# Twelve filling products among the narrow products between convolution and mixing

**Trace summary.** One profiled execution on the slowest core, in us unless ns is written; L12 is line 12 of the kernel. 1 busy time (PEld: TensorE's weight loads), 2 busy tenths in 40 slices (PEclk: granted clock), 3 DMA queues, 4 the chain that ended last, 5 costly groups with the idle time before them and its releaser, 6 DMA issues.

```text
span 8795.0 us, 398344 instructions
## 1 busy us (share of the span) xinstructions
PE 8380.3 (95%) x142786; PEld 5405.2 (61%) x142786; DVE 6972.1 (79%) x23330; ACT 5056.7 (57%) x12674; POOL 867.8 (10%) x3733
## 2 busy tenths in 40 slices
PE   1999999999999999999999999999999999999999
PEld 0384673946749376483855838567394674937648
DVE  6877878878788787888778787787887878878776
ACT  1474563746648465473655747556474664846547
POOL 2101001010010101101000010100101001010010
PEclk9999999999999999999999999999999999999999
DMA  5454454544536445464444545445454453644533
GB/s 156 125 138 132 119 146 116 150 132 123 145 112 161 127 128 141 114 159 127 127 136 117 151 126 139 135 120 149 115 153 129 123 145 111 161 127 128 140 99 95
DMA packets 743449, 1160.39 MB, mean 132 GB/s; under 512 B 108632, under 2 KB 250856, under 8 KB 742968
## 3 DMA queue, kind: packets, MB, share of 16 engines
q1 hardware_dynamic: 743096, 1155.29, 48.3%
HBM read 878.03 MB, written 276.82 MB: 131 GB/s over the span
## 4 chain that ended last, share of the span: by engine, by line
PE 89%; DMA 3%; SPq 2%; issue 2%; DVE 2%; POOL 1%; ACT 0%; DVEq 0%; POOLq 0%; ACTq 0%
PE tps L538 24%; PE tps L456 10%; PE tps L448 10%; PE tps L460 8%; PE tps L453 5%; PE pbf L559 5%; PE pj L559 5%; PE tps L543 4%; PE pbf L554 4%; PE pj L554 3%; PE pj L437 3%; DMA xs<-in_x 1%; SPq L287 1%; PE pbf L562 1%; PE pj L562 1%
## 5 line engine op out<-in xcount | busy, mean ns | idle before, releaser
L538 PE MATMUL tps<-wring,xparts 32*128 32x64 f32 x65536 | 2486.4, 283 | 26.9 <-ACT tcols L688 19.4
L538 PEld LDWEIGHTS tps<-wring,xparts 32*128 32x128 f32 x65536 | 2276.3, 191 | 353.7 <-issue 348.5
L619 ACT ACTIVATE yp<-tps 128x256 f32<-128x256 f32 x1024 | 649.3, 634 | 1856.5 <-PE tps L460 1751.1
L688 ACT ACTIVATE tcols<-tps 128x1024 f32<-128x1024 f32 x1024 | 1049.4, 1025 | 673.7 <-PE tps L543 673.7
L456 PE MATMUL tps<-xs,wc 128*128 128x512 f32 x2048 | 1125.0, 631 | 0.0
L543 PE MATMUL tps<-wring,xparts 32*128 32x64 f16 x49152 | 1111.8, 190 | 0.0
L993 DVE TENSOR_TENSOR acc<-xparts,tr 128x256 f32<-128x256 f32 x1024 | 435.5, 425 | 814.6 <-ACT xparts L642 813.2
L543 PEld LDWEIGHTS tps<-wring,xparts 32*128 32x128 f16 x49152 | 1069.1, 113 | 0.0
L448 PE MATMUL tps<-xs,wc 128*128 128x512 f32 x2048 | 980.2, 601 | 73.3 <-POOL halo L365 72.5
L460 PE MATMUL tps<-xs,wc 128*128 128x512 f32 x2048 | 1044.6, 591 | 0.0
L907 DVE SCALAR_TENSOR_TENSOR junk<-x,tr 128x128 bf16<-128x128 f32 x4096 | 943.2, 285 | 0.0
(11 more groups left out here) (209 smaller groups left out, 12749.7 us busy)
## 6 DMA issues: line engine op xcount, KB each, us to landing
xs<-in_x SPq DMA_DIRECT2D x2048, 256.0 KB, 4.1
out<-halo SPq DMA_DIRECT2D x1024, 256.0 KB
halo<-in_x SPq DMA_DIRECT2D x3072, 64.0 KB, 2.2
wring<-wj_scratch SPq DMA_DIRECT2D x1024, 128.0 KB, 4.1
wj_scratch<-wring SPq DMA_DIRECT2D x64, 128.0 KB, 2.4
x<-in_d_all SPq DMA_DIRECT2D x1, 1152.0 KB
x<-in_e_main SPq DMA_DIRECT2D x1, 576.0 KB
x<-in_e_halo SPq DMA_DIRECT2D x12, 24.0 KB
```

What stands on the lines that cost most here:

```text
L538: last = nc.tensor.matmul(tps[:, W * q + o:W * q + o + 4 * C], xw[rows, v, t, sg, p], wplain[rows, u, t], start=t == 0, stop=False)
L688: nc.scalar.activation(tcols[:, v].rearrange("k m (q n) -> k q m n", q=4), tps[:].rearrange("k (q m n) -> k q m n", q=4, n=2 * C)[:, :, 0: ...
```

**Timings so far.**

| | us |
|---|---|
| median of 3 runs | 8816.49 |
| lowest, highest | 8809.01, 8825.05 |
| the profiled execution | 8796.8 |
| its span | 8795.0 |
| TensorE busy (PE) | 8380.3, 95% |
| VectorE busy (DVE) | 6972.1, 79% |
| ScalarE busy (ACT) | 5056.7, 57% |
| mean granted clock of TensorE | 0.972 |

**Reference program.**

```python
def reference(x, ...):            # x: 16 images, 16 channels, 512 x 512, float32
    # layer 0: group norm, then a 3x3 convolution whose kernel is mixed per image
    x = x + _L0_conv_ref(_gn(x), w_experts, bias, fc_w, fc_b)
    # layer 1: group norm, real FFT, a complex 3x3 convolution of the spectrum, inverse FFT
    x = x + _L1_conv_ref(_gn(x), w_real, w_imag, b_real, b_imag)
    return x
```

```python
X = jnp.fft.rfftn(x, axes=(-2, -1), norm='backward')
Yr = _rconv(Xr, wr) - _rconv(Xi, wi) + b_real[:, None, None]
Yi = _rconv(Xr, wi) + _rconv(Xi, wr) + b_imag[:, None, None]
return jnp.fft.irfftn(lax.complex(Yr, Yi), axes=(-2, -1), norm='backward')
```

**Patch.** A second helper issues the same filling product as `keep_warm`, into the fourth bank of `tps` instead of `pbf`. That bank was last read by VectorE for the last slot of the convolution, and is next written by the first product of the mixing with `start=True`. Four such products stand behind the products of line 494, four behind those of line 502, two behind the wide products of line 515 and two behind those of line 521.

```diff
+            def fill_columns(n):
+
+                for _ in range(n):
+                    nc.tensor.matmul(cps[3], h16[:, 0, 0, 0], h16[:, 0].rearrange("k a b c -> k (a b c)"), start=True,
+                                     stop=True)
+
...
                 last.then_inc(s["g1_jps"], 1)
+                fill_columns(4)
 
                 pe.wait_ge(s["g1_rt"], b + 1)
...
                 last.then_inc(s["g1_aps"], 1)
+                fill_columns(4)
                 pe.wait_ge(s["g1_srz"], b + 1)
                 settle(pe)
...
                 for t in range(3):
                     nc.tensor.matmul(pf[:], fwt[:, t], rf[:, t].rearrange("k a b c -> k (a b c)"),
                                      start=t == 0, stop=False)
+                fill_columns(2)
                 pe.wait_ge(s["g1_bt"], b + 1)
...
                 last.then_inc(s["g1_frows"], 1)
+                fill_columns(2)
                 settle(pe)
```

**Estimate beforehand.** TensorE was taken to bound the kernel where the change acts: 42 us of fillers against 110 saved (130 less 20 of waits) gives -68 us if every fall goes; expecting most, -56 us, 8760 us, range 8715 to 8866.

**Outcome.** Faster: a run takes 0.76% less time than it did.

| | before | after |
|---|---|---|
| median, us | 8820.77 (4 runs) | 8747.84 (4 runs) |
| lowest, highest, us | 8809.01, 8830.62 | 8745.22, 8772.73 |
| ratio, 95% interval | | 0.9924 [0.9902, 0.9946] |
| span of the profiled execution, us | 8795.0 | 8744.6 |
| mean granted clock | 0.972 | 0.983 |

The kernel became faster by 0.76%, about 67 us by the ratio. What moved is the time that TensorE spent at its half clock of 1.2 GHz. By the mean granted clock it was (1 - 0.972) x 2 x 8795 = 492 us before and (1 - 0.983) x 2 x 8744.6 = 297 us after.

The account below looks back on a forecast made before the run.

Parts of the forecast that it names:

- All products on the path, 42 us: Behind the narrow and wide products, all twelve fillers lie on TensorE's path: 0.22 us each, 2.6 us per image, 42 us.
- What half clock costs: After each fall some 18 us at half clock follow; full clock saves about half, 8 us an image, 130 us in all.
- if every fall were prevented: With no clock fall left in any of the 16 images, the sum is 42 - 110 = -68 us.
- most, not all, to be prevented: Of the clock falls in the 16 images, most but not all go: -56 us, 8760 us.
- A row misread: In one passage the clock holds 0.97 until the wide products are through; falls come 5 to 12 us after L494 begins.
- The other side: The mixing's slack start pulls the clock down anyway, later; 42 us paid for nothing, 8862 us; slower by over 0.2%: 0.34.
- The waits for ScalarE, some 20 us: At full clock TensorE would wait for ScalarE's copies, taking roughly 20 us off the 130 us saved.

**Why the prediction was right, and where a step of it missed.**

**The main cause.** The kernel became faster because TensorE spends less time at its half clock of 1.2 GHz at the start of each image's mixing: 92 us behind the 16 passages against 317 us before, worth 113 us, for 42 us of filling products. Before, the clock fell ahead of the mixing in every image and came back only at the mixing's first products back to rows; with the filling it fell ahead of the mixing in 4 images of 16, and in 3 of these it was back when the mixing began. It is the activity of the whole array in these places that does it (rows and columns not told apart), not their length: with the same twelve products on 32 rows and 32 columns of the array, in the same places and of the same length at the full clock, the kernel took 8932.8 us, 1.4% more than before (8806.7), and was at half clock for 498 us behind the passages.

**All products on the path, 42 us.** The prediction put all twelve on TensorE's own chain at 0.22 us each. The trace shows 0.86 and 0.97 us for four and 0.54 us for the two behind the wide products; the last two are hidden in the third image, since the chain there goes through ScalarE. That is 2.4 us of the 2.6. Right, a little high.

**What half clock costs.** It said that about 18 us at half clock follow each fall and that half of that comes back. Before, it was 17 to 31 us behind each passage, 20 on the mean (317 / 16). That half of it comes back fits all four kernels with full or small products to within 12 us.

**The step that failed: "if every fall were prevented", and "most, not all, to be prevented".** Fifteen of 16 passages still have a fall. In 14 of them the clock fell within the mixing instead, in its slack start in 13; in the third image 19 us after the narrow products began, where it had been 6.3 us before. What changed is the length, 3 to 7 us at half clock in thirteen of the sixteen, since the rise comes at the same products as before.

**The size, partly by luck.** The prediction's gain less the waits was 98 us (56 net and 42 paid), and the account shows 113 less 19 us of longer half clock elsewhere, which is 94. The terms were further off than the sum. All half-clock time behind the passages was worth 159 us (317 / 2), where the prediction had 130; the filling took away 71% of it, where the prediction's 98 of 110 us is 89%; the 20 us of waits did not come; and the 19 us elsewhere were in no term.

**A row misread.** The prediction said that in one passage the clock held until the wide products were through, and put the fall 5 to 12 us after the narrow ones began. The windows it used were laid by a fixed period and began 5 us ahead of that passage. By the chain of waits the narrow products began at 1523.63, the fall came at 1529.9, and the wide products then took 5.33 us, all at half clock. A window's row has to be set beside the instructions' own starts before it is read as "before" or "after" one of them.

**The other side.** It was that the slack start of the mixing pulls the clock down all the same, later, for nothing. The first half happened in 14 of 16 passages: in the third image the clock went to half some 2.5 us after TensorE had waited 1.36 us for VectorE's copy there. The second didn't, as it was back to 1.00 after 3.4 us: the half clock that the kernel before had ahead of the mixing and at its start was gone.

**The waits for ScalarE, some 20 us.** TensorE's idle time, span less busy, is 414.7 us before and 403.5 after: a faster clock did not turn into more waiting.

The Trainium skill, page "TensorE: Matmul & The Clock Gate", section "Part 1: The HAM clock gate", says that activity is what releases the throttle. By that rule the kernel with one-column float32 products in place of each filling product should lose the gain, and it did: 9121.9 us. The section "HAM oscillation — how this bites in real kernels" of that page of the Trainium skill warns of gaps in which TensorE is idle. The falls in this case are not all of that kind, and the measurement decides: with the small products the clock fell in a stretch in which TensorE was busy for 6.00 of 6.00 us, behind one with 5.91 of 6.00.

**Which places do what.** The eight products in the first two places alone gave 0.9960 of the time before, and 9 of 16 passages then had no fall ahead of the mixing. The four in the last two alone gave 0.9974; all 16 passages had the fall, but in 15 it was over by 1.4 us into the mixing. Both are apart from no change, and the two gains add. Why the same products keep the fall away in one passage and not in the next remains open.

**What to carry to other kernels.**

Where TensorE is the bound and a stretch of narrow products stands ahead of heavy work, price the stretch by the granted clock of what comes after it, not by its own length: 2.6 us of filling took 14 us at half clock away from each image. Put some where the fall begins and some right ahead of the heavy work: the first kept falls away, the last ended them. Fill with products that use all rows and columns of the array and write to a bank that nobody reads; a filler of the same length on a small part of it made this kernel slower by 1.4%. Read the granted clock itself: here it fell with TensorE busy without a gap.

**What the runs showed of the hardware that was not expected.**

- A product of 512 columns on 32 x 32 of the array took as long as one on 128 x 128 (374 and 379 ns with their tails, at the full clock), yet the second held the clock far better: 703 and 300 us at half clock in the whole execution.
- The small products left the kernel longer at half clock than no filling did, 703 us against 488. Diluting the stretch with them costs more than their own time.
- The clock came back at the same products with the full filling and without, not after a fixed time at half clock: 1.8 to 4.5 us after the first products back to rows began in 15 of 16 passages before, 2.0 to 3.5 us in 14 of the 15 with a fall after. These products use 128 rows and 128 columns of the array. Under the mixing's slot products ahead of them, on 32 rows each, it stayed at 0.50 in the kernel before: in the third image 12.8 us from the mixing's start to the rise, with TensorE busy for 11.59 us of it. That products on the whole array are what brings it back fits this and the run with small products, but no run takes it apart from the rest.
